# Layer 0's typed projection: all types' weights over masked rows, or rows sorted by type and one type's weights per block

## What was changed

Preparation now counts, for each node, its place among the nodes of its type, with each type's nodes rounded up to whole blocks of 128 (51 blocks at most). It writes the normed rows, each with its node's number as an extra value, by one indirect DMA a block to their places in `hsort`, which the constants stage has filled with blank rows. The projection reads sorted blocks, takes the weights and the bias of the block's one type by a register, and scatters queries and staged keys and values by node number (blank rows go to spare rows); the queries are read back into `qs` at the end.

```diff
@@ consts
+            done(nc.gpsimd.memset(c["blank"][:], 0.0))
+            done(nc.gpsimd.iota(c["blank"][:, :, D], [[P, 4]], base=NP, channel_multiplier=1, ...))
+        @block.sync
+        def _(sp):
+            sp.wait_ge(sem, 2)
+            for f in range(4):
+                sp.dma_start(dr["hsort"].rearrange("(s f p) d -> f p s d", p=P, f=4)[f],
+                             c["blank"][:, f].unsqueeze(1).to_broadcast([P, (SB + 1) // 4, HROW])).then_inc(c["blank_in"], 16)
@@ prepare_edges, GpSimd
+                pool.wait_ge(c["blank_in"], 64)
+                for b in range(NB):
+                    n = NLAST if b == NB - 1 else P
+                    pool.wait_ge(h_set, b + 1)
+                    nc.gpsimd.indirect_dma_start(out=dr["hsort"], out_offset=bass.IndirectOffsetOnAxis(ap=posi[0:n, b:b + 1], axis=0),
+                                                 in_=hrow[0:n, b % HB], in_offset=None).then_inc(h_put[b % HB], 16)
+                for k in range(HB):
+                    pool.wait_ge(h_put[k], 16 * len(range(k, NB, HB)))
@@ prepare_edges, VectorE (ahead of the statistics of x)
+                for t in range(T):
+                    step(nc.vector.tensor_tensor_scan(count[:, t], c["ones"][0:NB], tm[:, t], 0.0, ALU.mult, ALU.add))
...
+                nc.vector.tensor_copy(posi[:], psum[:, 0, P:P + NB]).then_inc(s_norm, 1)
@@ prepare_edges, ScalarE
+                act.wait_ge(s_norm, 2)
+                for b in range(NB):
+                    k = b % HB
+                    if b >= HB:
+                        act.wait_ge(h_put[k], 16 * (b // HB))
+                    nc.scalar.activation(hrow[:, k, D:D + 1], c["piota"][:], ACT.Copy, bias=float(b * P))
+                    nc.scalar.activation(hrow[:, k, 0:D], xs[:, b], ACT.Relu, bias=shift[:, b:b + 1], scale=scale[:, b:b + 1]).then_inc(h_set, 1)
@@ project
-        raw = sb("braw", [96, 3 * D])
+        raw = sb("braw", [96, T, 3 * D])
-        stage = sb("stage", [P, 2, 2, R, D])
+        stage = sb("stage", [P, 2, R, 2, D])
@@ project, GpSimd
+                for b in range(SB):
+                    m = b % 4
+                    where = bass.IndirectOffsetOnAxis(ap=ids[:, m:m + 1], axis=0)
+                    pool.wait_ge(id_done, b + 1)
+                    pool.wait_ge(q_out, b + 1)
+                    nc.gpsimd.indirect_dma_start(out=dr["q"], out_offset=where, in_=qrow[:, b % 2], in_offset=None).then_inc(q_put[b % 2], 16)
+                    for k in range(8):
+                        pool.wait_ge(rel_out[k], b + 1)
+                    nc.gpsimd.indirect_dma_start(out=dr["kv"].rearrange("(n r) d -> n (r d)", r=R), out_offset=where,
+                                                 in_=stage[:, b % 2].rearrange("p r n d -> p (r n d)"), in_offset=None).then_inc(kv_put[b % 2], 16)
@@ project, SyncE
-                        sp.dma_start(dr["kv"]..., stage[:, m % 2, n]).then_inc(wr[m % 2][n], 16)
+                    sp.dma_start(hs[:, m], dr["hsort"]...[ds(b, 1)]...).then_inc(h_in[m], 16)
...
+                for n in range(2):
+                    sp.wait_ge(q_put[n], 16 * ((SB + 1 - n) // 2))
+                sp.dma_start(qs[:, 0:NB - 1], dr["q"][0:(NB - 1) * P]...).then_inc(q_back, 16)
+                sp.dma_start(qs[0:NLAST, NB - 1], dr["q"][(NB - 1) * P:N]).then_inc(q_back, 16)
@@ project, VectorE
-                    for t in range(T):
-                        ins = tt(hT[:, m % 2, t], src, pick[:, m, t].unsqueeze(1).to_broadcast([P, 2, P]), ALU.mult)
-                    nc.vector.tensor_copy(qs[:, ds(b, 1)]..., psQ[:, 0:D]).then_inc(q_out, 1)
+                    if later(b, 2):
+                        dve.wait_ge(q_put[m % 2], (q * 2 + m // 2) * 16)
+                    nc.vector.tensor_copy(qrow[:, m % 2], psQ[:, 0:D]).then_inc(q_out, 1)
@@ project, TensorE
+                        if m == LO % 4:
+                            pe.load(regs, v["styp"][0:1, ds(b, 4)])
+                        kind = pe.snap(regs[(m - LO) % 4], min_val=0, max_val=T - 1)
-                    for t in range(T):
-                        for g in range(2):
-                            mm(psKV[:], hT[:, m % 2, t, g], wkv[:, g, t], start=(t == 0 and g == 0), stop=False)
-                            mm(psQ[:, 0:D], hT[:, m % 2, t, g], wq[:, g, t], start=(t == 0 and g == 0), stop=False)
+                    for g in range(2):
+                        mm(psKV[:], hT[:, m % 2, g * P:(g + 1) * P], of_kind(wkv[:, g], 0, W), start=(g == 0), stop=False)
+                        mm(psQ[:, 0:D], hT[:, m % 2, g * P:(g + 1) * P], of_kind(wq[:, g], 0, D), start=(g == 0), stop=False)
...
@@ edge_scores, TensorE
                 pe.sem_inc(dst_done, 4)
+                pe.wait_ge(node_in, 32)
```

More of the change, by code:

```diff
@@ L28 @@
 BIG = 1e30
+SB = 51
+HROW = D + 4
+HB = 6
 EPS = 1e-5
@@ L89, in scratch, with consts @@
     )
-def consts(nc, ctx):
+def consts(nc, ctx, dr):
     def sb(name, shape, dt=F32):
@@ L98, in consts @@
              one=sb("one", [P, 1]), pint=sb("pint", [P, 1], I32), eps=sb("eps", [P, 1]),
-             nbeg=sb("nbeg", [P, NB]))
+             nbeg=sb("nbeg", [P, NB]), blank=sb("blank", [P, 4, HROW]), blank_in=nc.alloc_semaphore("blank_in"))
     sem = nc.alloc_semaphore("const_done")
@@ L104, in _ @@
             done = Chain(pool, sem)
+            done(nc.gpsimd.memset(c["blank"][:], 0.0))
+            done(nc.gpsimd.iota(c["blank"][:, :, D], [[P, 4]], base=NP, channel_multiplier=1,
+                                allow_small_or_imprecise_dtypes=True))
             done(nc.gpsimd.memset(c["ones"][:], 1.0))
@@ L314, in prepare_edges @@
         tmh = sb("tmh", [NB, T, P], BF16)
+        count = sb("tcount", [NB, T, P])
+        whole = sb("twhole", [NB, T])
+        lower = sb("tlower", [NB, NB])
+        over = sb("tover", [NB, T, NB])
+        blocks = sb("tblocks", [NB, T])
+        end = sb("tend", [NB, 2])
+        offset = sb("toffset", [NB, T])
+        pos = sb("tpos", [NB, P])
+        posi = sb("tposi", [P, NB], I32)
+        skind = sb("tskind", [1, 2, SB])
+        hrow = sb("hrow", [P, HB, HROW])
         psum = tmp.enter_context(nc.psum_tensor("ps_prep", [P, 4, 512], F32))
@@ L320, in prepare_edges @@
         x_in, s_bn, s_ag, s_sq = map(sem, ("prep_x_in", "prep_bn", "prep_ag", "prep_sq"))
+        s_type, s_place, s_norm, h_set = map(sem, ("prep_type", "prep_place", "prep_norm", "prep_h_set"))
+        h_put = [sem(f"prep_h_put{k}") for k in range(HB)]
         flat = [dst, src, etype]
@@ L350, in _ @@
             def _(sp):
[L351 removed]
+                sp.wait_ge(s_init, 12)
                 for n, a in enumerate(flat):
@@ L427, in _ @@
                 step(tsc(b128[0:NT], bvt[0:NT], float(P), None, ALU.mult))
+                for t in range(T):
+                    step(nc.vector.tensor_tensor_scan(count[:, t], c["ones"][0:NB], tm[:, t], 0.0, ALU.mult, ALU.add))
+                step(tsc(lower[:], c["iota"][0:NB, 0:NB], c["piota"][0:NB, 0:1], None, ALU.is_gt))
+                nc.vector.tensor_copy(whole[:], count[:, :, P - 1]).then_inc(s_type, 1)
+                dve.wait_ge(s_place, 1)
+                step(tt(over[:], psum[0:NB, 0, 64:64 + T].unsqueeze(2).to_broadcast([NB, T, NB]),
+                        c["nbeg"][0:NB].unsqueeze(1).to_broadcast([NB, T, NB]), ALU.is_gt))
+                step(nc.vector.tensor_reduce(blocks[:], over[:], AX.X, ALU.add))
+                step(nc.vector.tensor_copy(end[:, 0:1], blocks[:, 0:1]))
+                step(tt(end[:, 1:2], blocks[:, 0:1], blocks[:, 1:2], ALU.add))
+                step(tsc(offset[:], psum[0:NB, 0, 32:32 + T], 1.0, None, ALU.subtract))
+                step(nc.vector.scalar_tensor_tensor(out=offset[:, 1:T], in0=end[:], scalar=float(P), in1=offset[:, 1:T], op0=ALU.mult, op1=ALU.add))
+                for t in range(T):
+                    step(nc.vector.scalar_tensor_tensor(out=count[:, t], in0=count[:, t], scalar=offset[:, t:t + 1], in1=tm[:, t], op0=ALU.add, op1=ALU.mult))
+                step(tt(pos[:], count[:, 0], count[:, 1], ALU.add))
+                tt(pos[:], pos[:], count[:, 2], ALU.add).then_inc(s_type, 1)
+                step(tsc(skind[:, 0], viota[0:1, 0:SB], end[0:1, 0:1], None, ALU.is_ge))
+                step(nc.vector.scalar_tensor_tensor(out=skind[:, 1], in0=viota[0:1, 0:SB], scalar=end[0:1, 1:2], in1=skind[:, 0], op0=ALU.is_ge, op1=ALU.add))
+                step(nc.vector.tensor_copy(v["styp"][:], skind[:, 1]))
+                dve.wait_ge(s_place, 2)
+                nc.vector.tensor_copy(posi[:], psum[:, 0, P:P + NB]).then_inc(s_norm, 1)
                 dve.wait_ge(x_in, 32)
@@ L434, in _ @@
                     nc.vector.bn_aggr(mv[:, b], stats[:, b]).then_inc(s_ag, 1)
+                dve.wait_ge(s_sq, 1)
+                step(nc.vector.reciprocal(scale[:], std[:]))
+                nc.vector.scalar_tensor_tensor(out=shift[:], in0=mv[:, :, 0], scalar=-1.0, in1=scale[:], op0=ALU.mult, op1=ALU.mult).then_inc(s_norm, 1)
                 dve.wait_ge(s_got, 64)
```

(133 more changed lines are left out.)

26 lines of the change are left out of this document (12 added, 14 removed).

## The program it belongs to

```python
h = jnp.maximum(_layernorm(x, axis=-1), 0.0)
def typed_linear(inp_, W, b):            # W: (3, 256, 256), one matrix per node type
    y = jnp.einsum('ni,tio->tno', inp_, W) + b[:, None, :]
    return y[node_type, ar]
k = typed_linear(h, Wk, bk).reshape(n, 4, 64)     # and q, v in the same way
k_rel = jnp.einsum('nhd,rhde->rnhe', k, rel_att)  # 6 relations
v_rel = jnp.einsum('nhd,rhde->rnhe', v, rel_msg)
key_e, val_e = k_rel[edge_type, edge_src], v_rel[edge_type, edge_src]
att = (q[edge_dst] * key_e).sum(-1) * rel_pri[edge_type] / sqrt(64)
...
```

## Baseline

| | before |
|---|---|
| median of 3 runs | 4695.33 us (4687.55 to 4701.94) |
| the profiled execution's own time | 4699.63 us |
| its span in the profile | 4697.9 us |
| mean granted TensorE clock | 0.792 |
| TensorE matmuls busy | 2830.0 us (60%) |
| VectorE busy | 3034.3 us (65%) |
| GpSimd busy | 2074.6 us (44%) |
| bytes moved | 815.94 MB, 174 GB/s over the span |

### Its profile

The page is one execution under the profiler, slowest core; times in us unless marked ns, Lnnn a source line. Parts: engine busy times, 40 slices in busy tenths (PEclk is TensorE's granted clock), DMA queues, the critical chain, the costliest instruction groups (busy, mean ns, idle before and its releaser), DMA issues. The chain is left out here.

```text
span 4697.9 us, 56406 instructions
## 1 busy us (share of the span) xinstructions
PE 2830.0 (60%) x10793; PEld 1814.8 (39%) x10794; DVE 3034.3 (65%) x6076; ACT 1521.1 (32%) x3846; POOL 2074.6 (44%) x2102
## 2 busy tenths in 40 slices
PE   0799997666666665000077777666455566655653
PEld 0455554434334333000055555344234444444442
DVE  5333334555555555899889999666456666666657
ACT  0122222333333332322023333333243344334444
POOL 1000004777777776000033333222277777777751
PEclk9999998677776777555599999799677777777776
DMA  5344447999999998100056655000266666666652
GB/s 155 105 141 142 139 135 241 315 313 315 317 314 313 315 315 275 32 0 0 22 197 202 200 197 196 20 18 17 51 174 189 190 193 194 186 190 192 193 155 89
DMA packets 648049, 815.94 MB, mean 174 GB/s; under 512 B 155094, under 2 KB 552310, under 8 KB 647602
## 3 DMA queue, kind: packets, MB, share of 16 engines
q1 hardware_dynamic: 532228, 457.32, 30.5%
q0 software_dynamic: 115696, 357.28, 25.1%
HBM read 541.33 MB, written 274.25 MB: 174 GB/s over the span
## 5 line engine op out<-in xcount | busy, mean ns | idle before, releaser
L821 POOL DMA_INDIRECT rows<-kv,kvi x880 | 832.2, 946 | 889.6 <-DVEq L893 621.8
L1721 POOL DMA_INDIRECT g_rows<-x1t,srci x880 | 847.6, 963 | 286.8 <-issue 257.8
L866 PE MATMUL psD<-qs,hot 128*128 x1760 | 692.9, 520 | 271.1 <-DVE prod L907 201.9
L907 DVE TENSOR_TENSOR prod<-rows,psD 128x256 f32<-128x256 f32 x880 | 367.2, 418 | 458.8 <-DMA rows<-kv,kvi 335.5
L1875 PE MATMUL g_psM<-g_rows,g_hot 128*128 128x264 f32 x1760 | 567.7, 477 | 77.4 <-DVE g_rows L1993 68.1
L1157 POOL TENSOR_TENSOR wv<-vrows,wgt 128x1024 f32<-128x1024 f32 x110 | 217.4, 1976 | 839.0 <-DMA vrows<-val_v 598.8
L866 PEld LDWEIGHTS psD<-qs,hot 128*128 128x128 f32 x1760 | 382.5, 251 | 528.5 <-issue 312.6
L1237 PE MATMUL psM<-wv,vhot 128*128 128x260 f32 x1760 | 444.9, 396 | 137.5 <-DVE run L1256 130.7
L1875 PEld LDWEIGHTS g_psM<-g_rows,g_hot 128*128 128x128 f32 x1760 | 388.0, 232 | 170.7 <-issue 94.5
L886 ACT ACTIVATE off<-psB,npiota 128x256 f32<-128x256 f32 x440 | 207.8, 472 | 668.1 <-PE psB L857 666.8
L1237 PEld LDWEIGHTS psM<-wv,vhot 128*128 128x128 f32 x1760 | 317.5, 190 | 264.8 <-DVE run L1256 218.4
(11 more groups left out here) (364 smaller groups left out, 4629.7 us busy)
## 6 DMA issues: line engine op xcount, KB each, us to landing
val_v<-rows SPq DMA_DIRECT2D x220, 512.0 KB, 5.2
vrows<-val_v SPq DMA_DIRECT2D x220, 512.0 KB
kv<-stage SPq DMA_DIRECT2D x98, 768.0 KB, 4.7
sums_v<-g_run SPq DMA_DIRECT2D x110, 528.0 KB, 3.6
g_drow<-drow_v SPq DMA_DIRECT2D x55, 512.0 KB
rows<-kv,kvi POOLq DMA_INDIRECT x880, 4.9
g_rows<-x1t,srci POOLq DMA_INDIRECT x880
g_ndt<-nodeb SPq DMA_DIRECT2D x440, 6.0 KB
```

The lines of the kernel that those rows point to most:

```text
L821: nc.gpsimd.indirect_dma_start(out=rows[:, k], out_offset=None, in_=table, in_offset=bass.IndirectOffsetOnAxis(ap=index[:, i * SLOTS + k:i ...
L866: nc.tensor.matmul(psD[:, k % 4, 0:cols], hot[:, t % 2, j * P:(j + 1) * P], node[:, ds(blk[t], 1)].rearrange("p o d -> p (o d)"), start=Tr ...
L907: ins = nc.vector.tensor_tensor(prod[:, k % 4], rows[:, k, 0:D], psD[:, k % 4, 0:D], ALU.mult)
L1721: nc.gpsimd.indirect_dma_start(out=rows[:, i % NBUF, k, 0:ROW1], out_offset=None, in_=dr["x1t"], in_offset=bass.IndirectOffsetOnAxis(ap=v[ ...
```

## Forecast, written ahead of the run

The prediction took TensorE's matmuls to bound the projection, with stores nearly as tight after the change: 205 us saved there less 90 us added by fill, reload, preparation and bias gives 115 us, so 4580 us, range 4490 to 4690.

## Measured

Faster: a run takes 2.6% less time than it did.

The changed kernel takes 4572.39 us (median of 4 runs, 4568.83 to 4575.82), beside 4698.18 us before (4687.55 to 4701.94): a ratio of 0.9739, 95% interval 0.9721 to 0.9756. The profiled execution's span is 4571.2 us beside 4697.9, 126.7 us less. Its stages stand in time as follows; each start is that of the stage's first instruction in the trace.

The account below looks back on a forecast made before the run.

Parts of the forecast that it names:

- four of six pairs of matmuls a block: Projection: keeping two of six key-value and query matmul pairs, 1.29 us apart, takes 5.2 us off about 12.0 us a block.
- The block's new pitch: Projection: 6.9 us a block if nothing else binds, estimated 7.5 us with queued scatters and register loads.
- The saving from the first turned block to the next stage's first gather: Projection: 51 blocks at 7.5 us, 383 us, in place of 49 at 12.0, 588 us: 205 us saved.
- The strongest way to slower: Projection: large-row scatters at half the direct rate, about 160 GB/s, 11 us a block, about 4760 us; slower given 0.11.
- Preparation's longer end: Preparation: 49 scatters after the root, one every 1.3 us, 64 us in all, end it about 40 us later.
- The fill of blank rows: Ahead of the first loads: 6.9 MB of blank rows at 313 GB/s add about 22 us.
- The queries' read-back: Before the edge stage's products: reloading 6.4 MB of queries at 313 GB/s adds about 20 us on the path.
- Splitting the bias over three times the columns: Bias splitting over three times the columns: adds 8 us.
- The sum: Whole kernel: 205 us saved less 90 us added leaves 115 us, 4580 us.

## Afterwards

### Why the prediction was right

**The main cause: four of six pairs of matmuls a block are gone from a stage that TensorE sets.** The forecast read this from 565 us of matmul in a 578 us stretch and priced a pair at 1.29 us, 5.2 us a block. Both directions were shown. The changed kernel with all six pairs put back, each block multiplied three times by its one type's weights, took 4840 us in place of 4572, a block every 12.03 us in place of 7.02; the kernel before with two pairs a block (the other two types' products left out), and nothing else changed, took 4443 us in place of 4698, a block every 6.85 us. The rival, that masks or stores in the block's shape had set the pace, would have left the first below 4650 us and the second above 4550.

**The block's new pitch was forecast at 7.5 us and measured 7.02.** 6.9 us was the forecast's sum of TensorE's work alone, and the trace has that much (352.28 us in 51 blocks); 0.6 had been added for scatters that queue behind each other, and for registers. The scatters did not hold the stage where it ran steadily: between 300 and 500 us the waits name no DMA, and the transfers' share there is 0.64. The pitch is 0.17 us above the 6.85 of the kernel with two pairs alone. Before the products of every fourth block, where the code loads the registers, weight loads stand still for up to 0.9 us, which would be about that much a block; no run left the registers out, so this is argued. The saving from the first turned block to the next stage's first gather was 213 us, for 205 forecast.

**The strongest way to slower, large-row scatters at some 160 GB/s and so 11 us a block, did not come.** Where the projection ran steadily the engines moved 259 GB/s in all, at a share of 0.64, and a scatter of 1.57 MB landed 6.0 us after its issue (median).

**Preparation's longer end was forecast at 40 us and measured 52.** The mechanism was right: one scatter of 128 rows follows the other on GpSimd. Replaced by direct writes from SyncE, the same 49 blocks of rows started within 39.5 us in place of 67.2, and the time fell by 30 us to 4542. Two sizes were short. The pitch was 1.40 us on average (1.27 where it was steady, up to 2.4 early on, while other work of preparation ran) in place of 1.3; and 10 us passed between the last scatter's end and the next stage, for which the forecast's sum had room for about 5. The Trainium skill, "Perfetto Trace Analysis", in "What 'DMA-bound' means", lists the issuing engine's own track as one of the things a transfer can be bound on, its profiled window being the writing of descriptors and not the movement of data; this trace agrees: a scatter of 1.57 MB and one of 0.13 MB have the same record, 965 and 969 ns. The Trainium skill, "DMA: Bandwidth & Descriptors", in "Issuing engines are not separate DMA queues", says that initiating DMAs on several engines saves only the time to initiate them, which it calls usually small beside the DMA itself. Here it was not small: a scatter of rows landed in 2.5 us (median) and the next one came 1.40 us after it on GpSimd, where an issue on SyncE took 0.33 us (median); the kernel with direct writes, which are also not scattered, was faster by those 30 us.

**The fill of blank rows was forecast at 22 us and cost 18.8 at the start of preparation.** Its place ahead of the loads is not the whole of its cost: moved behind them, it freed 17.6 us at the start, the scatters then waited 15.5 us for it with their first rows ready, and the median stayed at 4571 us.

**The queries' read-back, forecast at 20 us on the path, was the step that failed: it cost about 5.** With it left out, and the queries at zero, the kernel took 4573 us, no less. In the trace it lengthens the gap between the last scatter and the first gather from 16.0 to 20.9 us, about 5 us, which is below what the runs resolve. The forecast had set it behind the scatters' end and ahead of the edge stage's products. It is under way while the stage waits for its scatters and closes, a gap of 16.0 us without any read-back, where the direct stores of before left 6.7. And the products do wait for it: TensorE starts 9.9 us after the first gather in place of 1.0. But the gathers take as long either way (1105.6 and 1105.1 us), so this wait costs the stage nothing.

**Two costs were not in the sum, and took the place of the one that was too large.** The closing of a stage behind GpSimd's scatters: 16.0 - 6.7 = 9.3 us, with the read-back left out; preparation shows the same, 11.5 us from the last scatter to the next stage, and 5.7 from the last write when SyncE writes the rows. What takes this time is not shown. And an edge stage 6.6 us longer (1105.6 in place of 1099.0 us from the first gather to the last), with the same work: each of its 880 gathers takes 953 ns on GpSimd in place of 946, and 880 x 7 ns is 6.2 us. It stays when the read-back is left out (1105.1 us), and does not come when the kernel before gathers from a part of the table (946 ns, 1098.9 us); its cause is open.

**The sum.** Splitting the bias over three times the columns was forecast at 8 us, and the projection's start-up grew by 6.3 (from 25.8 to 32.2 us). By the traces: 213.2 saved in the projection, the read-back and the longer closing already taken off, less 18.8 for the fill, 51.9 in preparation, 6.3 in start-up, 6.6 in the edge stage and 2.9 in the rest, is 126.7 us, for 115 forecast. The net came close partly by luck, as the terms' errors have different signs. On one side stand the pitch, 22 us better than forecast once the longer gap before the first gather (20.9 us in place of 6.7) is added back, the read-back with 15, the fill with 3 and the start-up with 2; on the other preparation with 12, the two missed costs with 9 and 7, and the rest with 3.

### What to carry to other kernels

Where matmuls fill a stage, cutting their number pays by their pitch times their count, until the next engine or the transfers bind; that can be priced from the rows before, and the cut alone (here 4443 us) is the bound to hold the whole design against. Reordering data to make the cut possible has costs of its own, and they stand in other stages: list every transfer that must end before a barrier, with the engine that issues it, since a short scatter every 1.3 to 1.4 us on GpSimd can be the longest chain of a stage in which little else is slow. A transfer that starts while a stage must wait for other transfers anyway costs little; take it out and measure before working on it.

### What the runs showed of the hardware

The transfer engines spent less time per byte in the kernel with long rows. In 200 us of steady projection, the kernel before with two pairs of matmuls a block and its direct stores in 1 KB pieces, then the changed kernel with rows of 12 KB (queues: packets, MB, share of the 16 engines):

```profile
q1 hardware_dynamic: 57293, 48.70, 75.5%
```

```profile
q0 software_dynamic: 5391, 47.90, 57.0%
q1 hardware_dynamic: 4175, 3.86, 7.4%
```

48.70 MB took 75.5% of the engines' time in 57293 packets, masks among them; 47.90 MB, queries among them, took 57.0% in 5391: a third more time per byte with short ones. The rows' length, the kind of queue and the masks' small packets changed together, so the share of each is not shown. The stage was not bound by the transfers in either, so the time does not show it.

The edge stage, at a DMA share of 0.95 to 0.96, seems as much bound by GpSimd's issue of its gathers, one every 1.25 to 1.26 us. Nearly all the idle time between them is the issue itself, as the lines of GpSimd between 620 and 1700 us after show:

```profile
L903 POOL DMA_INDIRECT rows<-kv,kvi x859 | 818.5, 953 | 261.8 <-issue 241.4 <-DMA val_v<-rows 11.6 <-DVEq L1002 8.8
```

The 7 ns more on each of 880 gathers, 6.2 us, agree with the 6.6 us by which the stage grew. No run changed the issue time alone, so this is argued and not shown; but a share of transfers near one does not by itself prove that the transfers are what a stage waits for.
